# An attention layer with experts: the first stage with DMA transposes in another order, weights in large rows, closing steps spread over the next group

## The edit

The weights `wqkva` and `agw` are laid out on the host so that each partition reads one long row, and `wqbaug` is sent with its gaps filled with zeros. Statistics run two tiles ahead of the normalisation (four small buffers in place of two), with four `lnb` buffers in place of three. Of a group's closing steps the squares' matmul is issued one tile earlier, and the key rotation and the latents stand together after the third tile of the next group. The weight merge and the first query move into the second and third group and use `psA` and `psB`; the last group's `psB` projection is cut in two, with the squares' matmul between.

```diff
+NST = 4
+NLN = 4
...
-    wqkva_d = din("wqkva", [D, 256])
-    wqbaug_d = din("wqbaug", [64, NH * 128])
+    wqkva_d = din("wqkva", [128, RT_F * 256])
+    wqbaug_d = din("wqbaug", [64, NH * 192])
...
-    agw_d = din("agw", [D, 136])
+    agw_d = din("agw", [128, RT_F * 136])
...
-        lnb = [one.take(f"lnb{i}", [128, D]) for i in range(3)]
+        lnb = [one.take(f"lnb{i}", [128, D]) for i in range(NLN)]
...
-            pl.dma_start(out=wqkva_b[:, :].rearrange("p (t c) -> p t c", c=256),
-                         in_=wqkva_d.rearrange("(t p) c -> p t c", p=128)).then_inc(d_wqkva, 16)
+            pl.dma_start(out=wqkva_b[:, :], in_=wqkva_d[:, :]).then_inc(d_wqkva, 16)
...
-            pl.dma_start(out=wqbaug_b[0:64, 0:NH * 192].rearrange("p (h c) -> p h c", c=192)[:, :, 64:192],
-                         in_=wqbaug_d.rearrange("p (h c) -> p h c", c=128)).then_inc(d_wq, 16)
+            pl.dma_start(out=wqbaug_b[0:64, 0:NH * 192], in_=wqbaug_d[:, :]).then_inc(d_wq, 16)
...
             te.wait_ge(d_ident, 16)
             for rt in range(RT_F):
+                te.wait_ge(x_ln, rt + 1)
                 if rt >= 2 * GR and rt % GR == 0:
                     values(rt - 2 * GR + 2)
                     values(rt - 2 * GR + 3)
                 if rt >= GR and rt % GR == 0:
-                    project(rt // GR - 1)
-                if rt >= GR and rt % GR == 2:
+                    project_begin(rt // GR - 1)
+                    project_a(rt // GR - 1)
+                    project_b(rt // GR - 1, range(RT_F))
+                if rt >= GR and rt % GR == 1:
                     squares(rt // GR - 1)
                 if rt >= GR and rt % GR == 3:
                     values(rt // GR * GR - GR)
                     values(rt // GR * GR - GR + 1)
+                if rt == 2 * GR - 1:
+                    merge_qk()
+                if rt == 3 * GR - 1:
...
+                    first_query(0, psA[:, :], psB[:, :])
+
+            first_query(1, psP[0][:, 0:512], psP[0][:, 512:1024])
+            last = RT_F // GR - 1
+            project_begin(last)
             values(RT_F - GR - 2)
+            project_a(last)
             values(RT_F - GR - 1)
-
-            merge_qk()
...
-            project(RT_F // GR - 1)
-            squares(RT_F // GR - 1)
+            project_b(last, range(RT_F // 2))
+            squares(last)
+            project_b(last, range(RT_F // 2, RT_F))
...
             inv_std(0)
+            inv_std(1)
             for rt in range(RT_F):
-                if rt + 1 < RT_F:
-                    inv_std(rt + 1)
+                if rt + 2 < RT_F:
+                    inv_std(rt + 2)
                 norm(rt)
...
             ln_stats(0)
+            ln_stats(1)
             for rt in range(RT_F):
-                if rt + 1 < RT_F:
-                    ln_stats(rt + 1)
+                if rt + 2 < RT_F:
+                    ln_stats(rt + 2)
                 norm_bias(rt)
-                if rt >= GR and rt % GR == 3:
+                if rt >= GR and rt % GR == 2:
+                    rope_keys(rt // GR - 1)
                     latents(rt // GR - 1)
-                if rt >= GR and rt % GR == 1:
-                    rope_keys(rt // GR - 1)
```

More of the change, by code:

```diff
@@ L32 @@
 NXT = 6
+NST = 4
+NLN = 4
 X_USES = []
 for _rt in range(RT_F):
-    if _rt >= GR and _rt % GR == 2:
+    if _rt >= 2 * GR and _rt % GR == 0:
+        X_USES += [("V", GR * (_rt // GR - 2) + i, half) for i in (2, 3) for half in (0, 1)]
+    if _rt >= GR and _rt % GR == 1:
         X_USES.append(("R", _rt // GR - 1))
@@ L38 @@
         X_USES += [("V", GR * (_rt // GR - 1) + i, half) for i in (0, 1) for half in (0, 1)]
-    if _rt >= 2 * GR and _rt % GR == 0:
-        X_USES += [("V", GR * (_rt // GR - 2) + i, half) for i in (2, 3) for half in (0, 1)]
-X_USES += [("V", RT_F - 2 * GR + i, half) for i in (2, 3) for half in (0, 1)]
+X_USES += [("V", RT_F - GR - 2 + i, half) for i in (0, 1) for half in (0, 1)]
 X_USES.append(("R", RT_F // GR - 1))
@@ L197, in build_full @@
         wqkva_b = one.take("wqkva_b", [128, RT_F * 256])
[L198 to L201, removed]
+        st6 = [one.take(f"st6{i}", [128, 24], F32) for i in range(NST)]
+        mv = [one.take(f"mv{i}", [128, 2], F32) for i in range(NST)]
+        rstd = [one.take(f"rstd{i}", [128, 1], F32) for i in range(NST)]
+        nbias = [one.take(f"nbias{i}", [128, 1], F32) for i in range(NST)]
         xtmp = [one.take(f"xtmp{i}", [128, D], F32) for i in range(NXT)]
-        lnb = [one.take(f"lnb{i}", [128, D]) for i in range(3)]
+        lnb = [one.take(f"lnb{i}", [128, D]) for i in range(NLN)]
         slab = [one.take(f"slab{i}", [128, RT_F * 512]) for i in range(2)]
@@ L265, in build_full @@
         a_lnrs, a_rstd, a_sq, a_lns, a_rs = sem("a_lnrs"), sem("a_rstd"), sem("a_sq"), sem("a_lns"), sem("a_rs")
-        d_T = [sem(f"d_T{i}") for i in range(3)]
+        d_T = [sem(f"d_T{i}") for i in range(NLN)]
         v_nb = sem("v_nb")
@@ L304, in _sync @@
                         :, :, rt % GR * 128:(rt % GR + 1) * 128],
-                    in_=lnb[rt % 3][:, :]).then_inc(d_T[rt % 3], 16)
+                    in_=lnb[rt % NLN][:, :]).then_inc(d_T[rt % NLN], 16)
                 if rt + NXT < RT_F:
@@ L380, in _pool @@
                              in_=wt_d[t * 128:(t + 1) * 128, :]).then_inc(d_wt[t], 16)
-            pl.dma_start(out=agw_b[:, :].rearrange("p (t c) -> p t c", c=136),
-                         in_=agw_d.rearrange("(t p) c -> p t c", p=128)).then_inc(d_agw, 16)
+            pl.dma_start(out=agw_b[:, :], in_=agw_d[:, :]).then_inc(d_agw, 16)
             pl.dma_start(out=bcat_b[:, :], in_=bcat_d[:, :]).then_inc(d_bcat, 16)
@@ L387, in _tensor, with project_begin @@
         def _tensor(te):
-            def project(g):
+            def project_begin(g):
                 if g == 0:
@@ L392, in project @@
                 for rt in range(GR * g, GR * (g + 1)):
-                    te.wait_ge(d_T[rt % 3], 16 * (rt // 3 + 1))
+                    te.wait_ge(d_T[rt % NLN], 16 * (rt // NLN + 1))
                 if g >= 1:
@@ L396, in project, with project_a, project_b @@
                     te.wait_ge(v_ct, g)
[L397 to L402, removed]
+                if g == 1:
+                    te.wait_ge(v_wqk, 1)
+                if g == 2:
+                    te.wait_ge(v_qx, 1)
+            def project_a(g):
+                for t in range(RT_F):
+                    mm = te.matmul(psA[:, :], wqkva_b[:, t * 256:t * 256 + 128],
+                                   slab[g % 2][:, t * 512:(t + 1) * 512], start=(t == 0),
+                                   stop=(t == RT_F - 1), skip_group_check=True)
+                mm.then_inc(t_PA, 1)
+            def project_b(g, ts):
+                for t in ts:
+                    mm = te.matmul(psB[:, :], wqkva_b[:, t * 256 + 128:(t + 1) * 256],
+                                   slab[g % 2][:, t * 512:(t + 1) * 512], start=(t == 0),
+                                   stop=(t == RT_F - 1), skip_group_check=True)
+                if t == RT_F - 1:
+                    mm.then_inc(t_PB, 1)
             def wait_x(k):
@@ L434, in merge_qk, with first_query @@
                 for h in range(NH):
-                    mm = te.matmul(psP[0][0:64, h * 64:(h + 1) * 64], wqnt_b[:, h * 64:(h + 1) * 64],
+                    ps = psA if h < 8 else psB
+                    mm = te.matmul(ps[0:64, h % 8 * 64:(h % 8 + 1) * 64], wqnt_b[:, h * 64:(h + 1) * 64],
                                    wknt_b[:, h * 64:(h + 1) * 64], start=True, stop=True)
                 mm.then_inc(t_wqk, 1)
+            def first_query(c, ps_a, ps_b):
+                te.matmul(ps_a, wqbaug_b[:, 0:128], rqT[:, c * 512:(c + 1) * 512],
+                          start=True, stop=True).then_inc(t_Qa, 1)
+                te.matmul(ps_b, wqbaug_b[:, 128:256], rqT[:, c * 512:(c + 1) * 512],
+                          start=True, stop=True).then_inc(t_Qb, 1)
             te.wait_ge(d_ident, 16)
             for rt in range(RT_F):
+                te.wait_ge(x_ln, rt + 1)
                 if rt >= 2 * GR and rt % GR == 0:
@@ L450, in _tensor @@
                     values(rt // GR * GR - GR + 1)
+                if rt == 2 * GR - 1:
+                    merge_qk()
+                if rt == 3 * GR - 1:
+                    te.wait_ge(v_wq, 1)
+                    te.wait_ge(v_wqk, 1)
+                    te.wait_ge(p_one, 4)
+                    first_query(0, psA[:, :], psB[:, :])
+            first_query(1, psP[0][:, 0:512], psP[0][:, 512:1024])
+            last = RT_F // GR - 1
+            project_begin(last)
             values(RT_F - GR - 2)
+            project_a(last)
             values(RT_F - GR - 1)
-            merge_qk()
[L455 to L463, removed]
-            project(RT_F // GR - 1)
-            squares(RT_F // GR - 1)
+            project_b(last, range(RT_F // 2))
+            squares(last)
+            project_b(last, range(RT_F // 2, RT_F))
```

(80 more changed lines are left out.)

## The computation

```python
x = L0_attn_hidden_states                       # [4, 2048, 2048] f32
# attention with low-rank queries and keys/values: 16 heads, ranks 64, rope on 64 of 128 columns
h = layernorm(x)
q = rms_norm(h @ wq_a) @ wq_b                   # wq_a [2048, 64]
ckv = h @ wkv_a                                 # [2048, 128]: 64 latent columns, 64 rope columns
kv = rms_norm(ckv[..., :64]) @ wkv_b            # per head: 64 key, 64 value columns
x = x + layernorm(softmax(q_roped @ k_roped.T * 128**-0.5) @ v @ wo)
# a 2048 x 2048 linear layer with 8 low-rank experts of rank 16, two of them per row
h = layernorm(x)
x = x + layernorm(h @ W.T + b + top2_lora(h))
```

## Baseline

| what | before |
|---|---|
| time, median of 3 | 650.24 us |
| the profiled execution: its time, its span | 650.39 us, 648.8 us |
| spans of the 8 cores | 641.7 to 648.8 us |
| busy, PE / VectorE / ScalarE | 514.2 / 364.6 / 357.6 us |
| first scores of attention (line 517) | 161.86 us |
| DMA from 0 to 180 us: hardware queue q1, software queue q0 | 59.5%, 21.0% of 16 engines |

### Its profile

The page is one execution under the profiler, slowest core; times in us unless marked ns, Lnnn a source line. Parts: engine busy times, 40 slices in busy tenths (PEclk is TensorE's granted clock), DMA queues, the critical chain, the costliest instruction groups (busy, mean ns, idle before and its releaser), DMA issues.

```text
span 648.8 us, 7812 instructions; the slowest of 8 cores (641.7 to 648.8 us)
## 1 busy us (share of the span) xinstructions
PE 514.2 (79%) x2624; PEld 230.5 (36%) x2624; DVE 364.6 (56%) x656; ACT 357.6 (55%) x458; POOL 24.6 (4%) x59
## 2 busy tenths in 40 slices
PE   0000643737999999999999999985999999999974
PEld 0000211203344444444444444433444444444432
DVE  1621345345476666666666666377285585585633
ACT  0512183651699999999999999802123223223211
POOL 8000000002400000000000000000000000000000
PEclk9999958668699999999999999996999999999988
DMA  7999978730999991000000003050031130010111
GB/s 178 248 210 220 255 198 210 111 65 3 147 168 171 168 162 30 1 1 1 1 1 2 0 2 122 9 195 0 2 131 66 65 131 35 31 66 1 66 66 65
DMA packets 47896, 58.38 MB, mean 90 GB/s; under 512 B 37808, under 2 KB 39856, under 8 KB 43888
## 3 DMA queue, kind: packets, MB, share of 16 engines
q1 hardware_dynamic: 38624, 41.95, 23.4%
q0 software_dynamic: 9232, 15.93, 16.5%
HBM read 57.03 MB, written 8.39 MB: 101 GB/s over the span
## 4 chain that ended last, share of the span: by engine, by line
PE 74%; DVE 7%; SPq 5%; DMA 4%; issue 4%; ACT 4%; DVEq 0%; ACTq 0%
PE psS L517 18%; PE psO L530 17%; PE psF L608 17%; PE psW L575 7%; SPq L302 5%; PE psA L399 3%; DMA slab<-lnb 3%; PE psB L399 2%; DMA xtmp<-x_full 2%; DVE st L834 2%; PE psPr L472 1%; PE psX L427 1%; ACT lnb L690 1%; PE psPr L486 1%; PE psPr L507 1%
## 5 line engine op out<-in xcount | busy, mean ns | idle before, releaser
L749 ACT ACTIVATE eS<-psS 128x1024 bf16<-128x1024 f32 x256 | 245.2, 1027 | 13.5 <-PE psS L517 11.1
L517 PE MATMUL psS<-QX,cT 128*128 128x512 bf16 x512 | 154.7, 385 | 2.8 <-DVE cT L870 2.8
L530 PE MATMUL psO<-eS,V 128*65 128x512 bf16 x512 | 153.5, 382 | 0.6 <-ACT eS L749 0.6
L608 PE MATMUL psF<-Wt,lnT 128*128 128x512 bf16 x512 | 118.0, 386 | 4.3 <-DVE xr L1077 4.1
L530 PEld LDWEIGHTS psO<-eS,V 128*65 128x65 bf16 x512 | 57.3, 112 | 60.7 <-DVE O_s L916 3.9
L399 PE MATMUL psA<-slab,wqkva_b 128*128 128x512 bf16 x64 | 21.5, 510 | 65.7 <-DMA slab<-lnb 65.5
L608 PEld LDWEIGHTS psF<-Wt,lnT 128*128 128x128 bf16 x512 | 50.1, 99 | 64.3 <-issue 8.7
L517 PEld LDWEIGHTS psS<-QX,cT 128*128 128x128 bf16 x512 | 42.2, 98 | 52.5 <-ACT eS L749 27.5
L575 PE MATMUL psW<-wo_b,woL 128*128 128x512 bf16 x224 | 50.0, 379 | 3.7 <-ACT a_sb L783 3.7
L1060 DVE BATCH_NORM_STATS2 st6f<-psF 128x6 f32<-128x512 f32 x32 | 21.5, 692 | 55.5 <-PE psF L621 55.5
L834 DVE BATCH_NORM_STATS2 st<-xtmp 128x6 f32<-128x512 f32 x64 | 39.5, 679 | 18.7 <-DMA xtmp<-x_full 18.3
(11 more groups left out here) (120 smaller groups left out, 473.5 us busy)
## 6 DMA issues: line engine op xcount, KB each, us to landing
xtmp<-x_full SPq DMA_DIRECT2D x16, 1024.0 KB, 7.8
Wt<-wt POOLq DMA_DIRECT2D x16, 512.0 KB, 54.2
xr<-x_full SPq DMA_DIRECT2D x8, 1024.0 KB, 6.4
out<-xr SPq DMA_DIRECT2D x7, 1024.0 KB, 3.9
wo_b<-wo POOLq DMA_DIRECT2D x1, 4096.0 KB, 32.0
wqkva_b<-wqkva POOLq DMA_DIRECT2D x1, 1024.0 KB, 36.2
out<-xr SPq DMA_DIRECT2D x4, 256.0 KB, 2.5
agw_b<-agw POOLq DMA_DIRECT2D x1, 544.0 KB, 76.3
```

The source lines that it names most:

```text
L517: mm = te.matmul(psS[g % 2][:, c * 512:(c + 1) * 512], cT[:, kt * 128:(kt + 1) * 128], QX[h % 2][:, c * 512:(c + 1) * 512], start=True, st ...
L530: mm = te.matmul(psO[i % 3][0:65, :], Vsb[kt][:, h * 65:(h + 1) * 65], eS[g % NE][:, c * 512:(c + 1) * 512], start=(kt == 0), stop=(kt == ...
L608: te.matmul(psF[:, c * 512:(c + 1) * 512], lnT2[q % 2][:, t * 128:(t + 1) * 128], Wt_sb[t][:, c * 512:(c + 1) * 512], start=(t == 0), stop ...
L749: ac.activation(eS[g % NE][:, :], psS[g % 2][:, :], AF.Exp, scale=SCALE).then_inc(a_exp, 1)._wait_ge(t_S, g + 1)
```

## Expected

Ahead of the first scores no engine was full, and DMA had the highest floor, 60 us. An earlier last projection (20 us) and larger weight rows (3 us) gave 650 - 20 - 3 = 627 us; 8 times in 10 between 615 and 639.

## Timing with the edit

New time over old: 1.0102, so slower.

The kernel became slower: 657.99 us in place of 650.3 us, ratio 1.0102 (95% interval 1.0066 to 1.0137). The forecast was 627 us.

A forecast was written before the change was run, and what follows sets the result against it.

The forecast's parts named there:

- What bounds the stage: Ahead of the first scores: a relay with no engine full; VectorE's key rotation delays the next statistics; DMA has the highest floor.
- the hole between two transposes: Transpose and load queue, 75.3 to 82.3 us: VectorE idle 20.55 us, key rotation ahead of next statistics; same in every group.
- The step that failed: Ahead of the first scores: transposes follow without holes, so the last projection begins near 131 us, 20 us earlier.
- The merge: Weight merge and first query, 145.9 to 150.5 us, move into earlier TensorE holes: up to 4.6 us, contained in the 150.5.
- The DMA floor: From 64 us: 60 us of DMA work takes 66 us at nine tenths use; last transpose near 130 us.
- The way to be slower: Transposes and loads crowd, 9 us per transpose instead of 5.6, about 672 us; chance of slower by over 0.2%: 0.03.
- The weight rows: First 64 us: larger weight rows relieve the crowded DMA, a guessed gain of 3 us.
- The tail: From the last projection to the first scores: stays about the same.

The follow-up runs named there:

- the two swaps: Changed kernel with each tile's normalisation on ScalarE and bias on VectorE moved ahead of the inverse deviation and statistics of the tile two on: 648.0 us, ratio 0.9970.

## Afterwards

### Why the prediction was wrong

**The main cause of the loss is the order of instructions on ScalarE and VectorE, in two places.** First, the look-ahead stands ahead of the normalisation: in each tile's turn the queue holds the statistics of the tile two on before the tile's own bias and normalisation, so a tile whose statistics are ready waits for a tile it does not need. The kernel before has this order too, with the statistics one tile on. Second, the weight merge and the first query were put into the middle of the groups, where VectorE waits for their matmuls ahead of the next statistics. With the closing steps between, the two make a relay through three engines: a tile normalised, value matmuls, merge, statistics, next tile normalised. Steps from one tile to the next of 9.2 and 11.0 us appear in the second group (76.5, 85.7, 96.7 us), while the normalisation itself takes 2.09 us. With the normalisation alone moved ahead of the look-ahead the kernel took 648.0 us; with the merge and the first query alone put back, 649.8 us; the change as made took 658.0 and the kernel before 650.3 us. With both undone, the bias computed a tile ahead and TensorE's wait left out, it took 637.3 us. The same without putting the merge back took 646.9 us, so the merge's place alone costs 9.6 us there. A third and smaller part, not clear of the noise, is TensorE's new wait for the current tile: without it alone, 655.2 us. Between runs of different sessions a difference of 1 or 2 us means nothing. Not run: the two swaps and the merge put back by themselves; the kernel before with its own look-ahead behind the normalisation, so what the second tile of look-ahead adds to an order that was there is not shown; the key rotation and the latents, or the squares, back at their old places.

**What bounds the stage: half right.** The forecast read that no engine is full and that VectorE's key rotation held up the next statistics. The trace after bears that out in part: the hole between two transposes that it pointed at (75.3 to 82.3 us) closed, and tile 6 was transposed at 78.7 us in place of 82.3.

**The step that failed** is "with statistics two tiles ahead, four normalised buffers and the rotation a tile later, the transposes should follow one another without holes". It took "two tiles ahead" for freedom and did not read where in each queue the look-ahead stands. The holes stayed: the transposes of tiles 6, 7 and 8 were issued at 78.7, 87.9 and 98.9 us, and the last projection began at 158.9 us where the forecast had 131. In these traces ScalarE and VectorE took their instructions in the order of the program (tile 7, its statistics done at 58.7 us, was normalised at 85.7 us, right behind the inverse deviation of tile 9 at 85.2), so early work placed ahead of urgent work was a wait. The Trainium skill, in "Trainium Architecture — The Big Picture", section "Inside one NeuronCore", says that each engine has an instruction stream of its own and that they meet only through semaphores; the trace agrees, with VectorE idle for 6.65 us ahead of the merge's result while tile 8, its own statistics done at 67.2 us, lay unnormalised.

**The merge was priced on the wrong engine.** The forecast said that merge and first query "move into earlier holes of TensorE", worth up to 4.6 us. TensorE did have the room (busy for 12.8 of the 31 us from 64 to 95 us), and the last group did shorten by 9.2 us, though with the merge and the query put back it grew again by under 3 us (23.4 against 20.7, medians of the cores), less than the 4.6 of the forecast. But their results are taken by VectorE, where the next statistics stand behind them, and the two groups in the middle grew by 15.5 us between them, in part by this and in part by the order of the look-ahead.

**The DMA floor was near in size, in part by luck.** The forecast added up 60 us of DMA work from 64 us on and put the last projection near 131 us if DMA were kept nine tenths busy. With the normalisation ahead of the look-ahead and the merge put back it starts at 135.2 us, and the kernel takes 637.3 us, 1.9% under before. But DMA is full there only from 64 to 95 us (share 1.03) and falls to 0.69 from 95 to 125 us, and the merge is back ahead of that projection, from where the forecast had moved it; what limits the later stretch was not tested. The way to be slower that the forecast named, transposes that crowd one another at 9 us each and a kernel of 672 us, did not come about: in the changed kernel a transpose lands 5.8 us after its issue, in the median, before 7.5 us, and in the kernel of 637.3 us 7.2 us.

**The weight rows were right in sign, and their size within the error.** The forecast guessed 3 us. With the short rows put back the kernel takes 662.3 us in place of 658.0, and the ratio to the kernel before goes from 1.0102 to 1.0194, some 6 us, with intervals that leave 2 to 10 us. The Trainium skill, in "DMA: Bandwidth & Descriptors", section "Rules for kernel authors", says of the shape of an SBUF tile, which settles how many descriptors a load has, that few large against many small has not been measured; here, with the tile unchanged and its source rows 16 KB long in place of 1 KB, the 1 MB of weights lands 11.7 us after its issue in place of 40.9. The gain does not show against the kernel before, though: its first projection starts at 62.1 us in the median of the cores, that of the changed kernel at 62.8, and with the short rows put back at 66.8. So something else in the change costs 4.7 us ahead of the first projection; which part of it, no run shows.

**The tail** was said to stay about the same; from the last projection to the first scores it takes 13.6 us in place of 11.5. Value matmuls and the squares' matmul now stand among the projection's, which spread over 10.1 us in place of 7.9; that they are the reason was not tested.

### What to carry to other kernels

In this kernel look-ahead cost time where it stood ahead of urgent work. Read a software pipeline engine by engine, and ask of each instruction what is ahead of it that it does not need. A step moved into the hole of one engine brings its consumer along; price the move on the engine that takes the result. When a large reordering disappoints, swap single lines before giving up the idea: here two swapped pairs of lines gained 10.0 us, and with the bias computed a tile ahead and TensorE's wait left out, which by themselves added little (646.9 us), putting the merge back gained another 9.6.

### What the runs showed that was not expected

Larger weight rows make the first input tile later and the first projection sooner. The first statistics of the changed kernel:

```profile
20.46 2.47 DVE L861 BATCH_NORM_STATS2 st<-xtmp 128x6 f32<-128x512 f32 x4 [20.46 <-DMA xtmp<-x_full]
```

With the short rows put back:

```profile
12.47 2.47 DVE L864 BATCH_NORM_STATS2 st<-xtmp 128x6 f32<-128x512 f32 x4 [12.47 <-DMA xtmp<-x_full]
```

And yet the first projection starts there at 69.3 us, against 66.6 us. Which of the loads on the two queues lands first changed with the length of the rows: the projection's weights land 11.7 us after their issue with the long rows and 40.9 with the short ones. An early first tile is thus no sign of an early first projection. Why the projection moves the other way was not tested: the kernel before, with the short rows too, starts it at 64.3 us.
